# Attention on one core: probabilities transposed into two alternating PSUM banks, P V once per four units, output projections of both heads in pairs of row tiles

**Profiler page.** The page is one execution under the profiler, slowest core; times in us unless marked ns, Lnnn a source line. Parts: engine busy times, 40 slices in busy tenths (PEclk is TensorE's granted clock), DMA queues, the critical chain, the costliest instruction groups (busy, mean ns, idle before and its releaser), DMA issues.

```text
span 826.7 us, 13306 instructions
## 1 busy us (share of the span) xinstructions
PE 776.9 (94%) x4712; PEld 578.2 (70%) x4712; DVE 567.5 (69%) x1355; ACT 518.4 (63%) x938; POOL 182.8 (22%) x204
## 2 busy tenths in 40 slices
PE   5499999999999999999999999999989998989896
PEld 2366677776777777677777767767766786768674
DVE  4466666587476657747665774766599789998885
ACT  2377686768658666865866686587546544545452
POOL 1010100010010001001000100010244467666675
PEclk9699999999999999999999999999999999999999
DMA  4906005002400500230050035000000000000000
GB/s 124 285 3 153 1 4 134 19 1 67 101 1 5 135 16 5 66 88 26 7 135 14 1 70 161 1 14 1 13 1 0 1 26 27 13 14 26 14 13 27
DMA packets 19874, 37.47 MB, mean 45 GB/s; under 512 B 3040, under 2 KB 3680, under 8 KB 19680
## 3 DMA queue, kind: packets, MB, share of 16 engines
q1 hardware_dynamic: 19808, 36.61, 17.0%
HBM read 9.34 MB, written 2.10 MB: 14 GB/s over the span
## 4 chain that ended last, share of the span: by engine, by line
PE 79%; DVE 11%; ACT 3%; issue 3%; DMA 1%; POOL 1%; SPq 0%; POOLq 0%; DVEq 0%; ACTq 0%
PE ob L322 15%; PE tb L311 15%; PE sc L300 13%; PE mcb L376 7%; PE sc L443 6%; PE mcb L370 5%; PE mcb L358 4%; PE mab L342 3%; DVE pt L897 2%; PE mab L346 2%; PE ob L480 1%; PE ob L483 1%; PE ob L481 1%; PE tb L468 1%; PE mcb L363 1%
## 5 line engine op out<-in xcount | busy, mean ns | idle before, releaser
L699 DVE TENSOR_REDUCE nmax<-sc 128x1 f32<-128x1024 f32 x128 | 156.7, 1224 | 135.4 <-PE sc L300 134.7
L539 ACT COPY pt<-tb 128x512 f32<-128x512 f32 x256 | 151.1, 590 | 142.7 <-PE tb L311 142.0
L311 PE MATMUL tb<-ident,prob 128*128 128x128 f32 x1024 | 161.0, 280 | 5.1 <-ACT pt L539 4.2
L300 PE MATMUL sc<-kst,qst 128*128 128x512 f32 x512 | 152.4, 420 | 9.2 <-DMA qst<-parts 9.2
L311 PEld LDWEIGHTS tb<-ident,prob 128*128 128x128 f32 x1024 | 115.8, 141 | 60.5 <-issue 37.8
L546 ACT ACTIVATE prob<-sc,nmax 128x1024 f32<-128x1024 f32 x128 | 144.9, 1132 | 8.5 <-DVE nmax L699 8.5
L322 PE MATMUL ob<-pt,v 128*64 128x256 f32 x1024 | 138.1, 391 | 1.2 <-ACT att L552 0.4
L1138 POOL TENSOR_SCALAR ve<-mv 128x4 f32<-128x4 f32 x48 | 14.2, 295 | 524.5 <-DVE mv L709 341.3
L300 PEld LDWEIGHTS sc<-kst,qst 128*128 128x128 f32 x512 | 88.4, 193 | 20.9 <-DMA qst<-parts 9.4
L322 PEld LDWEIGHTS ob<-pt,v 128*64 128x64 f32 x1024 | 62.9, 136 | 41.2 <-issue 22.6
L443 PE MATMUL sc<-kst,qst 128*128 128x512 f32 x256 | 80.7, 397 | 0.0
(11 more groups left out here) (140 smaller groups left out, 1107.6 us busy)
## 6 DMA issues: line engine op xcount, KB each, us to landing
qst<-parts SPq DMA_DIRECT2D x64, 256.0 KB, 4.2
kst<-parts SPq DMA_DIRECT2D x64, 128.0 KB, 2.4
xn<-x_in SPq DMA_DIRECT2D x8, 256.0 KB, 2.9
out<-pt SPq DMA_DIRECT2D x8, 256.0 KB, 2.0
x<-x_in SPq DMA_DIRECT2D x3, 512.0 KB, 6.2
cw<-c_w SPq DMA_DIRECT2D x2, 515.0 KB, 5.2
tab<-tables SPq DMA_DIRECT2D x1, 1024.0 KB, 7.2
tab<-moe_w SPq DMA_DIRECT2D x2, 512.0 KB, 5.6
```

Source lines behind the costliest of these rows:

```text
L300: last = nc.tensor.matmul(sc[h][:, kh * HALF:(kh + 1) * HALF], qst[par][h][:, low, qt * P:(qt + 1) * P], kst[par][h][:, kh * HALF:(kh + 1) ...
L311: last = nc.tensor.transpose(tb[:, i * P:(i + 1) * P], prob[h][:, kt * P:(kt + 1) * P], ident[:])
L539: nc.scalar.copy(pt[q % 2][:, h, 4 * fill:4 * fill + 4, (qt % 2) * P:(qt % 2 + 1) * P], tb[:].rearrange("p (k c) -> p k c", c=P)).then_inc ...
L699: nc.vector.tensor_reduce(nmax[:, u % 4:u % 4 + 1], sc[h][:], AX.X, ALU.max, negate=True).then_inc(max_done, 1)
```

**Starting point.**

| | before |
|---|---|
| median of 3 runs (lowest to highest) | 828.05 us (826.81 to 829.17) |
| the profiled execution: its own time, its span | 828.48 us, 826.7 us |
| granted TensorE clock | 0.987 |
| PE busy over the span | 776.9 us (94%) |
| DVE, ACT busy over the span | 567.5 us (69%), 518.4 us (63%) |
| PE busy, 170 to 210 us | 39.86 of 40 us |
| PE busy, 300 to 350 us | 49.86 of 50 us |
| PE busy, 400 to 450 us | 50.00 of 50 us |
| ACT busy, 300 to 350 us | 36.03 of 50 us |
| DVE busy, 300 to 350 us | 35.51 of 50 us |

**Reference program.**

```python
# per layer, x is (4, 1024, 128)
probs = jax.nn.softmax(jnp.einsum('bqhd,bkhd->bhqk', q, k), axis=-1)
att = jnp.einsum('bhqk,bkhd->bqhd', probs, v).reshape(b_, s_, h_)
x = x + att @ wo
xl2 = _ln(x, ln2_g, ln2_b)
hid = xl2 @ w1 + b1
hid = hid * jax.nn.sigmoid(1.702 * hid)
return x + hid @ w2
```

**Modification.** The banks `tb` and `ob` become one pair that every fill takes in turn: two fills of transposes per unit, and one fill for the whole P V product of a quarter (16 matmuls in a row) in every fourth unit. Both fills of transposes now stand together at the head of a unit. The output projection of a half is one item in place of two: its matmuls alternate between the heads, head 0 on array rows 0 to 63 into `mcb`, head 1 on rows 64 to 127 into `mab`. Projections of the next block begin one unit later. `pt` is laid out per tile of queries.

```diff
-A_T, A_QKV = 4, 6
+A_T, A_QKV = 5, 7
-C_ORDER = [("wo", 0, 0, 0), ("wo", 0, 1, 1), ("tx", 0, 0, 3), ("wo", 1, 0, 4), ("wo", 1, 1, 5), ("w1", 0, 0, 5),
+C_ORDER = [("wo", 0, 0, 0), ("tx", 0, 0, 3), ("wo", 1, 0, 4), ("w1", 0, 0, 5),
-C_LATE = [("w2", 0, 0), ("w2", 1, 0), ("wo", 1, 0), ("tx", 0, 0)]
+C_LATE = [("w2", 0, 0), ("w2", 1, 0), ("tx", 0, 0)]
...
-        pt = [sb(f"pt{i}", [P, HEADS, TILES, QCOLS]) for i in range(2)]
+        pt = [sb(f"pt{i}", [P, 2, HEADS, TILES, P]) for i in range(2)]
...
+        def pvbank(fill):
+            return (tb, ob)[fill % 2]
...
                 if fill == 0:
                     pe.wait_ge(exp_done, unit + 1)
-                after(pe, pt_done, 2 * unit + fill)
+                k = t_fill(n, u, fill)
+                after(pe, pv_drained, k - 1)
                 for i in range(4):
                     kt = 4 * fill + i
-                    last = nc.tensor.transpose(tb[:, i * P:(i + 1) * P], prob[h][:, kt * P:(kt + 1) * P], ident[:])
+                    last = nc.tensor.transpose(pvbank(k)[:, i * P:(i + 1) * P], prob[h][:, kt * P:(kt + 1) * P], ident[:])
...
-            def attend(n, par, q, r):
+            def attend(n, par, q):
+                k = o_fill(n, q)
+                pe.wait_ge(pv_drained, max(k - 1, t_fill(n, 4 * q + 3, 1) + 1))
...
-                for kt in (2 * r, 2 * r + 1):
+                for kt in range(TILES):
                     for h in range(HEADS):
-                        last = nc.tensor.matmul(ob[h * DH:(h + 1) * DH, 0:QCOLS], v[par][:, kt, h * DH:(h + 1) * DH],
-                                                pt[q % 2][:, h, kt, :], start=kt == 0, stop=kt == TILES - 1)
+                        last = nc.tensor.matmul(pvbank(k)[h * DH:(h + 1) * DH, 0:QCOLS], v[par][:, kt, h * DH:(h + 1) * DH],
+                                                pt[q % 2][:, :, h, kt, :], start=kt == 0, stop=kt == TILES - 1)
...
                     for t in range(HT):
                         c0 = half * HALF + t * P
-                        last = nc.tensor.matmul(mcb[:, t * P:(t + 1) * P], att[c * DH:(c + 1) * DH, c0:c0 + P],
-                                                wo[c * DH:(c + 1) * DH, :], start=True, stop=True)
+                        for h in range(HEADS):
+                            last = nc.tensor.matmul((mcb, mab)[h][:, t * P:(t + 1) * P], att[h * DH:(h + 1) * DH, c0:c0 + P],
+                                                    wo[h * DH:(h + 1) * DH, :], start=True, stop=True)
...
                 for u in range(UNITS):
                     transpose_probs(n, u, 0)
+                    transpose_probs(n, u, 1)
                     if u + 2 < UNITS:
                         scores(n, par, u + 2)
...
-                    transpose_probs(n, u, 1)
-                    if u >= 4:
-                        attend(n, par, u // 4 - 1, u % 4)
-                    elif has_c:
-                        attend(n - 1, 1 - par, QUARTERS - 1, u)
+                    if u >= 4 and u % 4 == 0:
+                        attend(n, par, u // 4 - 1)
+                    elif u == 0 and has_c:
+                        attend(n - 1, 1 - par, QUARTERS - 1)
...
             def iteration(n, par, has_a, has_c):   # ScalarE
                 for u in range(UNITS):
-                    if u % 4 == 0 and u >= 8:
-                        copy_attention(n, u // 4 - 2)
-                    if u == 0 and has_c:
-                        copy_attention(n - 1, 2)
+                    if u >= 5 and u % 4 == 1:
+                        copy_attention(n, u // 4 - 1)
+                    elif u == 1 and has_c:
+                        copy_attention(n - 1, QUARTERS - 1)
                     copy_probs(n, u, 0)
...
                     if u + 1 < UNITS:
                         exps(n, par, u + 1)
...
                     copy_probs(n, u, 1)
...
             # VectorE: both heads of a half together, after the maxima of units 0 and 4
+                    if has_c and u in (0, 4):
+                        attention_out(n - 1, 1 - par, u // 4)
```

More of the change, by code:

```diff
@@ L21 @@
 TILES = SEQ // P
+QUARTERS = 4
+QCOLS = SEQ // QUARTERS
 BLOCKS = LAYERS * BATCH
@@ L25 @@
 UNITS = TILES * HEADS
-QUARTERS = 4
-QCOLS = SEQ // QUARTERS
 CHUNKS = HID // P
@@ L64, with t_fill, o_fill @@
 PREP_AT = {9: 0, 11: 1, 15: 2}
-TAIL_AT = {0: 0, 1: 1, 4: 2, 5: 3, 6: 4, 7: 5, 8: 6, 9: 7, 10: 8, 11: 9, 12: 10, 13: 11, 14: 12, 15: 13, 16: 14, 18: 15}
+TAIL_AT = {0: 0, 4: 1, 5: 2, 7: 3, 8: 4, 9: 5, 10: 6, 11: 7, 12: 8, 13: 9, 14: 10, 15: 11, 16: 12, 18: 13}
 TWO_CBANKS = max(TAIL_AT) // STAGES + 1
 POOL_LOWS = MTILES * STAGES - 2
+BLOCK_FILLS = 2 * UNITS + QUARTERS
+def t_fill(n, u, half):
+    return BLOCK_FILLS * n + 2 * u + half + (u + 3) // 4 - (1 if (n, u) > (0, 0) else 0)
+def o_fill(n, q):
+    return BLOCK_FILLS * BLOCKS - 1 if (n, q) == (BLOCKS - 1, QUARTERS - 1) else BLOCK_FILLS * n + 9 * (q + 1) + 1
 def program(nc, x_in, a_w, wo_w, c_w, tables, ident_in, sel_in, iota_in, moe_w13, moe_w2, moe_w2s, gate_wt, gate_b, out):
@@ L133, in program @@
         combt = [sb(f"combt{i}", [P, MT], F32R) for i in range(2)]
-        spare = [pt[i][:].rearrange("p h k c -> p (h k c)") for i in range(2)]
+        spare = [pt[i][:].rearrange("p b h k c -> p (b h k c)") for i in range(2)]
         sg, gu = ([spare[0][:, (2 * k + i) * MT:(2 * k + i + 1) * MT] for i in range(2)] for k in range(2))
@@ L169, in program @@
         scores_ready, max_done, exp_done = sem("scores_ready"), sem("max_done"), sem("exp_done")
-        t_filled, pt_done, o_ready, o_drained = sem("t_filled"), sem("pt_done"), sem("o_ready"), sem("o_drained")
+        pv_filled, pv_drained, wo_drained = sem("pv_filled"), sem("pv_drained"), sem("wo_drained")
         rinv_done, mlp_filled, mlp_drained = sem("rinv_done"), sem("mlp_filled"), sem("mlp_drained")
@@ L207, in abank, with ptile @@
             return (mab, mcb, tb, ob)[i % 4] if n == 0 else mab
+        def pvbank(fill):
+            return (tb, ob)[fill % 2]
+        def ptile(n, t):
+            return pt[t // 2 % 2][:, t % 2]
         def cbank(g, p):
@@ L259, in _ @@
                 if n % BATCH == 0 and n > 0:
-                    sp.wait_ge(mlp_drained, C_FILLS * (n - 1) + C_IDX["wo", 1, 1] + 1)
+                    sp.wait_ge(mlp_drained, C_FILLS * (n - 1) + C_IDX["wo", 1, 0] + 1)
+                    sp.wait_ge(wo_drained, 2 * n)
                     sp.dma_start(wo[:], wo_w[layer - 1]).then_inc(wo_loaded, 16)
@@ L307, in transpose_probs @@
                     pe.wait_ge(exp_done, unit + 1)
-                after(pe, pt_done, 2 * unit + fill)
+                k = t_fill(n, u, fill)
+                after(pe, pv_drained, k - 1)
                 for i in range(4):
                     kt = 4 * fill + i
-                    last = nc.tensor.transpose(tb[:, i * P:(i + 1) * P], prob[h][:, kt * P:(kt + 1) * P], ident[:])
-                last.then_inc(t_filled, 1)
-            def attend(n, par, q, r):
-                if r == 0:
-                    pe.wait_ge(pt_done, 2 * (UNITS * n + 4 * (q + 1)))
+                    last = nc.tensor.transpose(pvbank(k)[:, i * P:(i + 1) * P], prob[h][:, kt * P:(kt + 1) * P], ident[:])
+                last.then_inc(pv_filled, 1)
+            def attend(n, par, q):
+                k = o_fill(n, q)
+                pe.wait_ge(pv_drained, max(k - 1, t_fill(n, 4 * q + 3, 1) + 1))
+                if q == 0:
                     pe.wait_ge(proj_drained, A_FILLS * (n + 1))
-                    after(pe, o_drained, QUARTERS * n + q)
-                for kt in (2 * r, 2 * r + 1):
+                for kt in range(TILES):
                     for h in range(HEADS):
-                        last = nc.tensor.matmul(ob[h * DH:(h + 1) * DH, 0:QCOLS], v[par][:, kt, h * DH:(h + 1) * DH],
-                                                pt[q % 2][:, h, kt, :], start=kt == 0, stop=kt == TILES - 1)
-                if r == 3:
-                    last.then_inc(o_ready, 1)
+                        last = nc.tensor.matmul(pvbank(k)[h * DH:(h + 1) * DH, 0:QCOLS], v[par][:, kt, h * DH:(h + 1) * DH],
+                                                pt[q % 2][:, :, h, kt, :], start=kt == 0, stop=kt == TILES - 1)
+                last.then_inc(pv_filled, 1)
             def stage_a(n, i):
@@ L332, in stage_a @@
                     pe.wait_ge(proj_drained, A_FILLS * n + i)
+                if i == 0:
+                    after(pe, wo_drained, 2 * (n - 1))
                 if i < 2:
@@ L352, in stage_c @@
                 if kind == "wo":
-                    if c == 0:
-                        pe.wait_ge(o_drained, QUARTERS * n + 2 * half + 2)
-                        pe.wait_ge(wo_loaded, 16 * (n // BATCH + 1))
+                    pe.wait_ge(pv_drained, o_fill(n, 2 * half + 1) + 1)
+                    pe.wait_ge(wo_loaded, 16 * (n // BATCH + 1))
+                    if n < BLOCKS - 1:
+                        pe.wait_ge(proj_drained, A_FILLS * (n + 2))
+                    else:
```

(68 more changed lines are left out.)

**Outcome.** Run time went up by 2.8%.

| | before | after |
|---|---|---|
| median of 4 runs (lowest to highest) | 827.86 us (826.81 to 829.17) | 851.01 us (849.26 to 851.52) |
| ratio to before | | 1.0283 (95% interval 1.0270 to 1.0296) |
| span of the profiled execution | 826.7 us | 849.7 us |
| PE busy | 776.9 us | 755.5 us |
| PE not busy (span less busy) | 49.8 us | 94.2 us |

A forecast was written before the change was run, and what follows sets the result against it. The prediction took PE to bound the attention stage; 34 us saved on PE less 24 us returning as waits left 10 us off 828, about 818 us, between 800 and 837; faster 0.63, within 0.3% 0.12, slower 0.25.

The forecast's parts named there:

- PE bounds the attention stage: Attention stage: PE busy 49.86 of 50 us, ACT and DVE about 36, so PE savings count until another engine's chain takes over.
- The P V product in one piece: P V on PE: four quarter parts take 4.08 us, one piece 3.61; 0.47 us for each of 31 quarters, about 14.
- Transposes side by side: Fills of transposes on PE: 0.58 us ahead of P V, 0.41 ahead of scores; at most 0.17 in 96 units, 12 counted.
- The projection pair: Output projection of a half: row tiles fully side by side save 17 us over 16 halves, otherwise little; 8 counted.
- 34 us less PE work in all: All of PE: shorter P V, transposes and projections together save about 34 us, with no work added.
- 24 us come back as waits: Over eight blocks: about 2 us a block in units 1 to 3, another 1 us in full units 5 to 14.
- the floor of 2.3: Units without P V, projection or MLP: waiting for the next exponentials on ACT, none can be shorter than 2.3 us.
- The 0.3 us more for the second fill: Same short units: the second fill waits for ACT's second copy, behind the exponentials, some 0.3 us more.
- Block 0, which might gain nothing: First block: with hardly anything else to do beside its attention units, it may gain nothing.
- Units 1 to 3, with VectorE's normalisation: Units 1 to 3 of a block, where DVE also has normalisation work: lose about 2 us in a block.
- The strongest way to a slower kernel: Lockstep with ACT and DVE costs 5 us a block, row tiles not overlapping: 26 saved, 40 lost, 842 us; slower 0.25.

**Why the prediction was wrong.**

**The main cause of the 851.01 us.** GpSimd makes two inverse deviations near the start of a block, that of the next block first, then that of the finished block, on which PE's transposes in unit 3 hang. The change moved the next block's variance on VectorE a unit later, behind the finished block's, and left GpSimd's order alone. So GpSimd stood waiting for a value that nothing needed yet, while the one that PE needed lay ready: ready near 326.8 us, begun at 330.35. PE waited 3.87 us in that block, 3.87 to 4.30 in each of six, and 25.5 us over the span, and the granted clock was 0.59 on the mean in the 4 us behind the wait. With these two steps of GpSimd exchanged and nothing else, the kernel took 821.60 us, 29.4 less; with the next block's variance put back in its old unit and GpSimd's order left, 823.86 us. Either edit turns a loss of 2.8% into a gain of 0.5 to 0.6%. In the last block of the changed kernel, which has no next block, the same wait is 0.72 us. With GpSimd's steps exchanged and, besides, the finished block's statistics made in unit 0, directly behind its output projection, the kernel took 817.24 us; it is called the kernel without the wait below.

The Trainium skill, page "TensorE: Matmul & The Clock Gate", section "Architectural detail: the array is 16× 32×32, not 1× 128×128", states that the queues of VectorE and ScalarE are strictly first in, first out, and so is that of each of GpSimd's cores. The trace agrees for GpSimd: at 329.02 us it began on the variance that came second, and on the one ready since 326.8 only behind it, at 330.35.

**Step by step.**

- *PE bounds the attention stage, so what leaves PE counts.* Right for the kernel before. In the changed kernel it holds except in unit 3.
- *The P V product in one piece saves 0.47 us a quarter, 14 us in all.* Right: 3.61 us in the changed kernel against four times 1.02.
- *Transposes side by side save up to 0.17 us a unit, 12 us in all.* Of the right size: the pair took 0.79 us behind other work, 0.89 behind a wait and 0.95 behind a P V, against 0.99 before.
- *The projection pair: 8 us, between nothing and 17.* The mechanism was right, the term was mis-sized. The pair takes 1.09 us, as one head did, so 16 of them are worth 17 us where all of it counts, an estimate (16 times 1.09). With the heads one after another, in the kernel without the wait, a group took 1.64 us and the kernel 8.0 us more. The Trainium skill, page "TensorE: Matmul & The Clock Gate", section "Part 3: Packing small matmuls — row/col tiling", says that matmuls in different row groups run at the same time in one array; the trace agrees, with records of both heads starting 0.01 us apart.
- *34 us less PE work in all.* Near, with a wrong term in it: in the kernel without the wait PE was busy 37.1 us less. The three terms by their distances from start to start come to about 43 (14, 12 and 17); where the other 6 went was not looked into. In the changed kernel itself PE was busy 21.4 us less, since about 14 us came back as the same work at the lower clock.
- *24 us come back as waits, 2 us in units 1 to 3 of a block and 1 us in units 5 to 14.* The total was right for the kernel without the wait, 24.8 us more idle, but not its parts. In one of its blocks (301.97 to 372.83 us) units 1 to 3 waited 1.0 us (0.32, 0.39 and 0.25), unit 4 0.2 and the full units 1.6 (0.28 and 0.44 for exponentials, 0.89 for activations ahead of the second MLP product). Units 1 and 2 were 2.45 us long, above the floor of 2.3 as described. The 0.3 us more for the second fill did not come: it started 0.49 us behind the first, against 0.43 elsewhere. Block 0, which might gain nothing, took 59.78 us from its first scores to the first projection, and 61.22 before.
- *Units 1 to 3, with VectorE's normalisation, lose about 2 us in a block.* This is the step that failed. In the changed kernel they lost 4.6 us of waiting (0.32, 0.38 and 3.87) and, at the lower clock behind it, 1.5 us more in that block and 2.3 on the mean. The step counted VectorE's work, but never followed the chain VectorE, GpSimd, VectorE to PE, and did not ask which of two values GpSimd takes first. The shift of the next block's normalisation (`A_T` from 4 to 5) was in the diff, and the kernel before showed GpSimd idle for 0.98 us between the two values, in the order in which it takes them.
- *The strongest way to a slower kernel: lockstep costs 40 us and, as the row tiles do not overlap, 26 us are saved, 842 us.* The two sums were near (44.4 us more idle, 21.4 less busy), the reasons were not. The waits for exponentials are 14.5 us in the changed kernel and 14.7 in the one with GpSimd's steps exchanged, which is faster than the kernel before, and the row tiles overlap. The 21.4 is small because of the lower clock; without the wait it is 37.1.

The predicted 818 us is close to the 817.24 us of the kernel without the wait. That does not save the prediction: the change did bring the inversion, which the sum leaves out. And the closeness is in part luck: the projection pair was put at 8 us where 17 were there to gain, and the parts of the waits were off in opposite directions.

**What to carry to other kernels.**

When an edit moves one stage of a software pipeline by a step, list on every engine that serves two stages the order in which it takes its values, and the order in which they now come. A small in-order engine with 21% of busy time can cost 3% of the kernel if it waits first for the value that nobody needs yet. Look in the timeline for a value that is ready while the engine that should take it waits for another one: the busy times do not show it. A block that lacks one of the two values, as the last one here, is a test that the trace holds already.

**What the runs showed of the hardware that was not expected.**

- A wait can cost more than its length. Behind a wait of 3.87 us PE's granted clock was 0.59 on the mean of 4 us, with 0.50 between 335 and 337 us, that is 1.2 of 2.4 GHz; the scores there took 2.05 us in place of 1.17. Behind the wait of 0.95 us in the kernel with GpSimd's steps exchanged it stayed at 1.00. Of the 29.7 us by which the exchange shortened the span, 13.7 are less busy time for the same instructions.
- Two f32 matmuls on array rows 0 to 63 and 64 to 127, with 128 columns each and in two PSUM banks, take the time of one, their weight loads included: 16 records in 1.09 us. Issued head after head, records of both still ran side by side for three of eight, and the group took 1.64 us, against 2.18 for two groups of one head each.
- A P V product in column tiles of 64 cost 1.02 us for each of four parts, with transposes and scores between them, and 3.61 us in one piece: 0.47 us a quarter for the breaks.
